# Cross-attention accumulator: from one layout to the other

**Profile.** One profiled execution on the slowest core, in us unless ns is written; L12 is line 12 of the kernel. 1 busy time (PEld: TensorE's weight loads), 2 busy tenths in 40 slices (PEclk: granted clock), 3 DMA queues, 4 the chain that ended last, 5 costly groups with the idle time before them and its releaser, 6 DMA issues. The chain is left out here.

```text
span 919.5 us, 15225 instructions; the slowest of 8 cores (910.1 to 919.5 us)
## 1 busy us (share of the span) xinstructions
PE 856.7 (93%) x4964; PEld 674.4 (73%) x4964; DVE 675.3 (73%) x1600; ACT 513.5 (56%) x1064; POOL 381.6 (42%) x475
## 2 busy tenths in 40 slices
PE   5789999998999999998999999989999999999897
PEld 3667687776777777776776877767767778768685
DVE  5565689999775899988767999986669777753333
ACT  3354368777442788775426777854258556631412
POOL 2256115665762365665641665676422001010012
PEclk8899999999999999999999999999999999999989
DMA  8515112134210232223211232241012221120720
GB/s 247 188 58 206 35 54 85 64 98 116 69 63 12 69 98 70 75 76 119 58 35 64 64 98 70 75 138 58 24 45 72 85 69 47 53 110 1 222 101 7
DMA packets 41775, 75.87 MB, mean 83 GB/s; under 512 B 4512, under 2 KB 16800, under 8 KB 40544
## 3 DMA queue, kind: packets, MB, share of 16 engines
q1 hardware_dynamic: 41696, 74.89, 25.6%
HBM read 64.26 MB, written 10.62 MB: 81 GB/s over the span
## 5 line engine op out<-in xcount | busy, mean ns | idle before, releaser
L776 ACT CAST x_pT_hi<-x_ps_pT 128x512 fp32r<-128x512 f32 x256 | 149.5, 584 | 135.3 <-PE x_ps_oT L609 124.2
L584 PE MATMUL x_ps_s<-x_kT_hi,x_q 128*128 128x512 f32 x512 | 209.2, 414 | 13.2 <-DVE x_max_new L940 10.5
L955 DVE TENSOR_TENSOR x_pT_lo<-x_ps_pT,x_pT_hi 128x512 fp32r<-128x512 f32 x256 | 175.7, 687 | 47.2 <-ACT x_pT_hi L776 45.3
L597 PE MATMUL x_ps_pT<-all_ident,all_p 128*128 128x128 f32 x1024 | 153.9, 273 | 5.5 <-DVE x_pT_lo L955 5.4
L597 PEld LDWEIGHTS x_ps_pT<-all_ident,all_p 128*128 128x128 f32 x1024 | 126.0, 141 | 39.8 <-DVE x_pT_lo L955 9.7
L761 ACT ACTIVATE all_p<-all_p,x_max_new 128x1024 f32<-128x1024 f32 x128 | 147.6, 1153 | 5.9 <-DVE x_max_new L940 5.7
L584 PEld LDWEIGHTS x_ps_s<-x_kT_hi,x_q 128*128 128x128 f32 x512 | 96.1, 188 | 49.0 <-DVE x_max_new L940 14.6
L609 PE MATMUL x_ps_oT<-x_pT_hi,x_v_hi 128*128 128x512 f32 x256 | 121.5, 475 | 1.0 <-ACT x_oT L782 1.0
L940 DVE CUSTOM_DVE_ANT_0 all_p<-x_ps_s,all_mask,x_max_mid 128x512 f32<-128x512 f32 x128 | 94.7, 745 | 14.3 <-PE x_ps_s L584 14.0
L609 PE MATMUL x_ps_oT<-x_pT_lo,x_v_hi 128*128 128x512 f32 x256 | 101.2, 395 | 0.0
L609 PE MATMUL x_ps_oT<-x_pT_hi,x_v_lo 128*128 128x512 f32 x256 | 100.9, 394 | 0.0
(11 more groups left out here) (221 smaller groups left out, 1709.8 us busy)
## 6 DMA issues: line engine op xcount, KB each, us to landing
x_q<-q_dram SPq DMA_DIRECT2D x30, 512.0 KB, 3.7
all_tw<-in_ffn_w SPq DMA_DIRECT2D x48, 256.0 KB, 2.7
x_c_in<-in_context SPq DMA_DIRECT2D x32, 256.0 KB, 3.2
ternary_dram<-x_trT SPq DMA_DIRECT2D x48, 128.0 KB, 1.9
all_p<-in_Wq SPq DMA_DIRECT2D x4, 1024.0 KB, 17.7
q_dram<-x_q SPq DMA_DIRECT2D x8, 512.0 KB, 2.9
all_mask<-in_mask SPq DMA_DIRECT2D x8, 512.0 KB, 6.6
x_c_in<-in_Wo SPq DMA_DIRECT2D x8, 512.0 KB, 3.6
```

The lines of the kernel that those rows point to most:

```text
L584: last = nc.tensor.matmul(ps_s[n % 2][:, :], q[:, unit % 2, a, r * P:(r + 1) * P], b[:, u // QT, c * BANK:(c + 1) * BANK], start=(k == 0), ...
L597: last = nc.tensor.transpose(ps_pT[n % 2][:, r * P:(r + 1) * P], p[:, u % 2, r, e * P:(e + 1) * P], ident[:, :])
L776: nc.scalar.copy(pT_hi[:, n % 2, :], ps_pT[n % 2][:, :]).then_inc(pT_hi_done, 1)
L955: nc.vector.tensor_tensor(pT_lo[:, n % 2, :], ps_pT[n % 2][:, :], f32(pT_hi[:, n % 2, :]), ALU.subtract).then_inc(pT_lo_done, 1)
```

**Timings so far.**

| | before |
|---|---|
| time, median of 3 | 922.77 us (920.5 to 922.97) |
| profiled execution, its own time | 921.28 us |
| span of its slowest core | 919.5 us (cores: 910.1 to 919.5) |
| TensorE busy | 856.7 us, 93% |
| VectorE busy | 675.3 us, 73% |
| ScalarE busy | 513.5 us, 56% |
| GpSimd busy | 381.6 us, 42% |
| DMA | 75.87 MB, mean 83 GB/s |

**Task.**

```python
q = rmsnorm((x @ Wq + bq) by head, qn_w)      # 16 heads x 128
k = rmsnorm((ctx @ Wk + bk) by head, kn_w)    # 4 heads, each for 4 query heads
v = ctx @ Wv + bv
scores = q @ k.T / sqrt(128) + mask
probs = softmax(scores)                       # over 4096 context rows
x = x + (probs @ v) @ Wo
```

**Patch.** The sum `o` is kept in the layout of the products (head dimension on the partitions). The transposes of J and O and the eviction between them are gone, and so is the clearing of `o`: the first part's products are copied into it. The factor of a query and head is then needed along the free dimension, the same on all partitions: `alpha` (128x4) is stored to a small tensor in DRAM and read back broadcast to 128 partitions (R), and GpSimd multiplies at F, five steps past the issue. In the last part the reciprocals of the totals take the same way (r, t). The projections q0 and q1 come behind Z7 in the list.

```diff
                 order.append(("H", part, n + 2))
-            if e == (1 if last else 4) and u >= 1:
+            if e == 1 and part >= 1:
+                order.append(("R", part, u))
+            if e == (1 if last else 2) and u >= 1 and part >= 1:
                 order.append(("J", part, u - 1))
+            if e == 1 and last:
+                order.append(("r", part, u))
+            if e == 6 and part >= 1:
+                order.append(("F", part, u))
+            if e == 4 and last:
+                order.append(("t", part, u))
             if e == 6 and u + 1 < UNITS:
                 order.append(("A", part, u + 1))
             if e == 7 and u + 1 < UNITS:
@@ -169,14 +177,14 @@
                 add(part, {STEPS - 5: "c0", STEPS - 1: "n0"}.get(n, ""))
                 if n in output_weights:
                     order.append(("P", part, output_weights.index(n)))
-        if not last:
+        if 1 <= part and not last:
             order.append(("J", part, UNITS - 1))
-    add(PARTS - 1, "b10 J7 b8 h0 b14 q0 O7 q1 Z7 m0 m1 k0 n1 h1 v0 k1 v1")
+    add(PARTS - 1, "b10 J7 b8 h0 b14 O7 Z7 q0 q1 m0 m1 k0 n1 h1 v0 k1 v1")
     return order
 
...
+                elif what == "B" and part >= 1:
+                    k = (part - 1) * UNITS + i
+                    sp.wait_ge(alpha_done, k + 1)
+                    if k >= 2:
+                        sp.wait_ge(alphaB_in, (k - 1) * 16)
+                    sp.dma_start(factor_dram[k % 2], alpha[:, k % 2, :]).then_inc(alpha_stored[k % 2], 16)
+                elif what == "R":
+                    k = (part - 1) * UNITS + i
+                    sp.wait_ge(alpha_stored[k % 2], (k // 2 + 1) * 16)
+                    if k >= 1:
+                        sp.wait_ge(o_scaled, k)
+                    sp.dma_start(alphaB[:, :], factor_dram[k % 2].rearrange("q h -> (q h)").partition_broadcast(P))\
+                      .then_inc(alphaB_in, 16)
+                elif what == "r":
+                    sp.wait_ge(rtotal_done, i + 1)
+                    if i >= 2:
+                        sp.wait_ge(rB_in, (i - 1) * 16)
+                    sp.dma_start(factor_dram[2 + i % 2], rtotal[:, i, :]).then_inc(rtotal_stored[i % 2], 16)
+                elif what == "t":
+                    sp.wait_ge(rtotal_stored[i % 2], (i // 2 + 1) * 16)
+                    if i >= 1:
+                        sp.wait_ge(joined, (PARTS - 2) * UNITS + i)
+                    else:
+                        sp.wait_ge(kn_done, PARTS * ET)
+                    sp.dma_start(rB[:, :], factor_dram[2 + i % 2].rearrange("q h -> (q h)").partition_broadcast(P))\
+                      .then_inc(rB_in, 16)
                 elif what == "O" and i == 2 * QT - 1:
 
-                    sp.wait_ge(oF_ps, 2 * QT)
+                    sp.wait_ge(oF_lo_done, 2 * QT)
...
-                elif what == "J":
-                    unit = part * UNITS + i
-                    pe.wait_ge(oT_done, unit + 1)
-                    wait_free(turn_free, oN_done, unit + 1)
-                    for r in range(GROUP):
-                        last = nc.tensor.transpose(ps_turn[:, r * P:(r + 1) * P], oT[:, r * P:(r + 1) * P],
-                                                   ident[:, :])
-                    last.then_inc(oN_ps, 1)
...
-                elif what == "O":
-                    pe.wait_ge(joined, part * UNITS + i + 1)
-                    wait_free(turn_free, oF_lo_done, i + 1)
-                    for r in range(GROUP):
-                        last = nc.tensor.transpose(ps_turn[:, r * P:(r + 1) * P], o[:, i, r * HD:(r + 1) * HD],
-                                                   ident[:, :])
-                    last.then_inc(oF_ps, 1)
...
                     pe.wait_ge(d_xT_done, 1)
                     pe.wait_ge(dw_in[0], 16)
-                    pe.wait_ge(oT_done, PARTS * UNITS)
+                    pe.wait_ge(o_summed, UNITS)
                     for j in range(2):
...
-                elif what == "U":
-                    unit = part * UNITS + i
-                    act.wait_ge(pv_done, (unit + 1) * ET)
-                    if unit >= 1:
-                        act.wait_ge(oN_ps, unit)
+                elif what == "U" and part == 0:
+                    act.wait_ge(pv_done, (i + 1) * ET)
+                    act.wait_ge(qT_ps, UNITS)
+                    nc.scalar.copy(o[:, i, :], ps_oT[:, :]).then_inc(oT_done, 1)
+                elif what == "U" and (part < PARTS - 1 or i < UNITS - 1):
+                    k = (part - 1) * UNITS + i
+                    act.wait_ge(pv_done, (part * UNITS + i + 1) * ET)
+                    if k >= 1:
+                        act.wait_ge(joined, k)
                     nc.scalar.copy(oT[:, :], ps_oT[:, :]).then_inc(oT_done, 1)
-                elif what == "J" and part < PARTS - 1:
-                    unit = part * UNITS + i
-                    act.wait_ge(oN_ps, unit + 1)
-                    if unit >= 1:
-                        act.wait_ge(joined, unit)
-                    nc.scalar.copy(oN[:, :], ps_turn[:, :]).then_inc(oN_done, 1)
...
                 elif what == "O":
-                    act.wait_ge(oF_ps, i + 1)
+                    act.wait_ge(joined, (part - 1) * UNITS + i + 1)
                     if i >= 1:
                         act.wait_ge(y_ps, i)
                     if i == 0:
                         act.wait_ge(bv_in, 16)
-                    nc.scalar.activation(oF_hi[:, :], ps_turn[:, :], ACT.Identity,
+                    nc.scalar.activation(oF_hi[:, :], o[:, i, :], ACT.Identity,
                                          bias=bv_sb[:, i // QT:i // QT + 1]).then_inc(oF_hi_done, 1)
...
-                elif what == "U" and part == PARTS - 1:
+                elif what == "r":
                     dve.wait_ge(total_done, part * UNITS + i + 1)
                     nc.vector.reciprocal(rtotal[:, i, :], total[:, i, :]).then_inc(rtotal_done, 1)
                 elif what == "J" and part == PARTS - 1:
-                    unit = part * UNITS + i
-                    dve.wait_ge(rtotal_done, i + 1)
-                    dve.wait_ge(oN_ps, unit + 1)
-                    dve.wait_ge(joined, unit)
-                    nc.vector.tensor_tensor(heads(oN[:, :]), heads(ps_turn[:, :]), over_heads(rtotal[:, i, :]),
-                                            ALU.mult).then_inc(oN_done, 1)
-                    dve.wait_ge(oN_done, unit + 1)
-                    dve.wait_ge(o_scaled, unit + 1)
-                    nc.vector.tensor_tensor(o[:, i, :], o[:, i, :], oN[:, :], ALU.add).then_inc(joined, 1)
+                    k = (part - 1) * UNITS + i
+                    dve.wait_ge(o_scaled, k + 1)
+                    if i < UNITS - 1:
+                        dve.wait_ge(oT_done, part * UNITS + i + 1)
+                        nc.vector.tensor_tensor(o[:, i, :], oT[:, :], o[:, i, :], ALU.add).then_inc(o_summed, 1)
+                    else:
+                        dve.wait_ge(pv_done, PARTS * STEPS)
+                        nc.vector.tensor_tensor(o[:, i, :], ps_oT[:, :], o[:, i, :], ALU.add).then_inc(o_summed, 1)
+                    dve.wait_ge(o_summed, i + 1)
+                    dve.wait_ge(rB_in, (i + 1) * 16)
+                    nc.vector.tensor_tensor(by_head(o[:, i, :]), by_head(o[:, i, :]), turned(rB[:, :]), ALU.mult)\
+                      .then_inc(joined, 1)
                 elif what == "O":
                     dve.wait_ge(oF_hi_done, i + 1)
                     if i == 0:
                         dve.wait_ge(bv_in, 16)
-                    nc.vector.scalar_tensor_tensor(oF_lo[:, :], ps_turn[:, :], bv_sb[:, i // QT:i // QT + 1],
+                    nc.vector.scalar_tensor_tensor(oF_lo[:, :], o[:, i, :], bv_sb[:, i // QT:i // QT + 1],
                                                    f32(oF_hi[:, :]), ALU.add, ALU.subtract).then_inc(oF_lo_done, 1)
...
-                elif what == "I":
-                    pool.wait_ge(qT_ps, UNITS)
-                    nc.gpsimd.memset(o[:, :, :], 0.0).then_inc(init_done, 1)
-                    pool.wait_ge(init_done, 3)
...
                 elif what == "B":
                     unit = part * UNITS + i
-                    pool.wait_ge(alpha_done, unit + 1)
-                    nc.gpsimd.tensor_tensor(total[:, i, :], total[:, i, :], alpha[:, unit % 2, :], ALU.mult)\
+                    if part == 0:
+                        pool.wait_ge(exp_done, (unit + 1) * GROUP)
+                        nc.gpsimd.tensor_copy(total[:, i, :], part_sum[:, i % 2, :]).then_inc(total_done, 1)
+                        continue
+                    k = (part - 1) * UNITS + i
+                    pool.wait_ge(alpha_done, k + 1)
+                    nc.gpsimd.tensor_tensor(total[:, i, :], total[:, i, :], alpha[:, k % 2, :], ALU.mult)\
                       .then_inc(total_scaled, 1)
-                    pool.wait_ge(total_scaled, unit + 1)
+                    pool.wait_ge(total_scaled, k + 1)
```

(67 more changed lines are left out.)

8 lines of the change are left out of this document (2 added, 6 removed).

**Estimate beforehand.** The prediction took TensorE to set the pace where the change acts. Savings of 16.7 and 1.0 us, less 2.4 for the end and 2.0 for waits, made 13.3 us: 909.5 us, range 903 to 915.

**Outcome.** Change in run time: +1.4%.

The changed kernel takes 937.15 us (median; the kernel before, timed beside it, 922.87 us). The ratio is 1.0136 with a 95% interval of 1.0099 to 1.0173: the change makes the kernel slower. Ratios leave out the executions in which a die was disturbed, medians do not. The profiled execution took 925.66 us, one of the fastest of the changed kernel; four others lay between 936 and 939 us and one at 954.7. The last experiments show where much of this spread comes from.

A forecast was written before the change was run, and what follows sets the result against it.

The forecast's parts named there:

- a group of four transposes costs 0.44 us: TensorE stream: each four transposes start 0.44 us before the next work; 38 groups removed inside it save 16.7 us.
- The window of 195 us: One middle part of the cross attention: TensorE busy 184.17 of 195 us at full clock, VectorE 158.66.
- VectorE and GpSimd keep nearly the same work: VectorE and GpSimd keep nearly the same number of passes, while ScalarE is relieved of 24 evictions.
- the last part gives 14 groups and, for the hops lost ahead of the output products, 1 us more: Last part: groups inside the stream save 0.44 us each; losing transpose-to-eviction hops before output products saves an estimated 1 us.
- The 2 us set aside for more waiting: With TensorE denser, VectorE's share rises to about 83% and some short waits for it grow: 2 us taken off.
- no transfer of factors is waited for: Small transfers: about 6 us from store to broadcast, five more steps until GpSimd multiplies, so none is waited for.
- the moved projections cost 2.4 us net: End of attention: query projections and their spreading stand behind the last output products; 2.5 us given back, net loss 2.4 us.
- The 4.9 us of work and waiting: End of attention: an estimated 3.5 us more on TensorE, then about 1.4 us of waiting for VectorE.
- The prediction's strongest way to a slower kernel: Sync queue waits for each store, delaying loads, or GpSimd delivers keys' normalisation late: about 930 us; slower by over 0.3%: 0.06.

The follow-up runs named there:

- The last experiments: Changed kernel with small loads and projections back: 920.56 us; changed kernel unaltered, again: 929.52 us; small loads, projections back and contiguous reads: 911.90 us.

**Why the prediction was wrong.**

It forecast 909.5 us and a faster kernel; the changed kernel takes 937.15 us, and its ratio to the one before is 1.0136. The saving in it was real, and three costs that come with the way the factors travel and the order of the end ate it up. With all three taken away the kernel took 911.9 us, 1.12% less than the kernel before (ratio 0.9888, 0.9861 to 0.9915). Taken back one at a time, from a ratio of 1.0098 (1.0060 to 1.0137) for the changed kernel in its second timing:

- the strided read of the broadcast factors: with these read contiguously (each query and head then gets another's factor) the ratio was 0.9993 (0.9961 to 1.0026);
- the factors of the last two units, which land late beside three loads of 1 MB: with these loads cut to a sixteenth it was 1.0026 (1.0001 to 1.0051);
- the query projections placed behind the last output products: put back, it was 1.0028 (0.9988 to 1.0069).

The intervals overlap, so which of the three costs most is not shown. Taken away last, with the other two already gone, the strided read gave 0.0093. The single gains overlap, since an end that waits for late factors also waits in part for the projections; together they are 0.0210.

The steps of the prediction:

- That a group of four transposes costs 0.44 us and that TensorE sets the pace in the first three parts: right. They gave 10.3 us, where 24 groups were priced at 10.6, but by luck in its parts: the first gave 7.7 us, 3.2 of them from shorter waits of TensorE that were not forecast, and the second and third only 1.8 and 0.8 where 3.5 each were expected. With all three costs gone the second part gave 3.8 us and the third 2.8. The window of 195 us that the prediction took for one middle part is longer than a part, which takes 188 us; its sum does not use it.
- That VectorE and GpSimd keep nearly the same work: this step failed. The number of passes is nearly the same, their duration is not. GpSimd's multiplication went from 1.04 to 1.55 us and VectorE's from 0.68 to 1.09, since the factors are no longer one number for a head, spread by the instruction, but 512 numbers read with a stride of four. While GpSimd's runs, a subtraction of VectorE beside it took 1.74 us in place of 0.69.
- That the last part gives 14 groups and, for the hops lost ahead of the output products, 1 us more, 7.2 us in all: failed, and this is the largest miss of the sum. The part took 5.6 us more. On one core TensorE had 4.4 us less to do there, but its idle time rose from 8.3 to 17.2 us (mean of the cores), because it now waits for VectorE's burst of sum, multiplication and reciprocal and for the subtractions behind GpSimd. On that core its waits for the eviction of scores rose from 1.7 to 6.4 us, and those of the output products for the finished sum, where 1 us was to be gained, from 2.5 to 6.2. Even with the three costs gone this part takes 184.7 us, against 182.4 before. The 2 us set aside for more waiting were far too few.
- That no transfer of factors is waited for: right for 22 of the 24 units and for most of the reciprocals (in the last part GpSimd waits for the factors of other units too, but with nothing else to do), wrong for the last two units. On one core, with the projections put back, 2 KB of reciprocals took 14.5 us to land, issued 3.8 us behind a load of 1 MB and behind four small loads; VectorE stood 5.4 us for them and TensorE 9.06 us. Whether a core is hit depends on the execution, which is a reason for the spread of the time from 924 to 939 us: with the loads cut and the projections back the executions that the ratio counts lie between 916.3 and 921.5 us.
- That the moved projections cost 2.4 us net: the mechanism was right and the size too small. The move alone, made on the kernel before, lengthened the end by 3.4 us at full clock and made the kernel 0.49% slower (4.5 us). The 4.9 us of work and waiting were priced well (5.15 measured); the output products came 1.8 us earlier there, and 2.0 us in the changed kernel without late factors, and not 2.5. In the changed kernel with the loads cut, the move made the end 5.8 us longer (32.8 us against 27.0), and the clock fell in it on all eight cores, to 0.90 or 0.95 on average.
- The clock was left out. On one core of the changed kernel the clock fell to 1.2 GHz in an idle time of 4.62 us near the end, for 6.8 us, and again behind the wait of 1.47 us for VectorE ahead of the key projection, for 3.4 us: its 32 matmuls took 5.44 us in place of 3.73. In the changed kernel the clock over the end is 0.82 to 0.95 on the eight cores, before it was 1.00 on all.

The prediction's strongest way to a slower kernel, that the sync queue waits in its order for each store and so holds others back, named the right queue and the wrong victim. The queue does wait, yet what comes late is not the keys' normalisation but the next factors, and only near the end, where the large loads run beside them.

What stays open: why the last part keeps 14.3 us of idle TensorE with all three costs gone. On one core its waits for the eviction of scores were then 5.8 us and those of the output products for the finished sum 5.8 us, against 1.7 and 2.5 before the change. Leaving out VectorE's sum and multiplication for seven units lowered the idle time to 10.4 to 14.3 us on six cores with the strided reads and large loads in place, which points to VectorE's order in that part, but no timing shows it. Open too is how the large loads delay the store of reciprocals: the load of 1 MB landed 6.2 us after its issue, and after it the transfer engines were busy for a share of 0.04 over 5 us with the store still under way. The four small loads ahead of the store landed late with it (7.1 to 12.9 us, against 5.1 to 6.9 on a core that was not hit), and no run left them out; with the large loads cut, one core still waited 8.7 us for such a store.

**What to carry to other kernels.**

Work taken from the engine that sets the pace pays only while that engine still does: where another has bursts close behind it, the trace before cannot show the waits that appear, so price them at the burst's length and not at the change of a mean share. When data are laid out anew, price the same number of passes again by operand: broadcast by the instruction, contiguous, and strided are three prices. A store and load through DRAM that an engine waits for in its order must be priced at the moment of the heaviest other transfers, small ones ahead of it in the queue included; issuing the large ones from another engine did not take them out of the way here.

**What the runs showed of the hardware.**

- Reading the second operand with a stride of four fp32 elements costs VectorE 1.09 us against 0.69 for 128x512, and GpSimd 1.55 against 1.29. GpSimd with the operand spread by the instruction takes 1.04 us. The Trainium skill ("GPSIMD Engine Reference", "Performance pitfalls for Q7 kernels") gives +50% for each element of a kernel on GpSimd's Q7 cores that reads with a step over 8 bytes; here, in a plain multiplication of two tensors with a step of 16 bytes in one of them, the stride costs GpSimd 20%. The measurement decides. VectorE's price for the same stride is 58%.
- A store of 2 KB and its landing take some 1.4 to 4.2 us on one core where the large loads are cut (on another, in a second run with this cut, up to 8.7), and up to 15.4 us where a load of 1 MB and four small ones were issued just before, whichever engine issued the large one.
- In every idle stretch of TensorE of 3.9 to 11.5 us near the end, or less than 1 us behind it, the core was at 1.2 GHz, for 6.8 to 13.7 us in one piece. Behind a wait of 1.47 us, the same on all eight cores, the clock fell on three and stayed at 2.4 GHz on five.
